# Attention with relative positions: raw position products one natural tile earlier, and two of eight subtractions of the maximum on ScalarE

**Trace summary.** How to read it: one execution, slowest core, us unless ns; L and a number is a source line. 1 busy time by engine, 2 the same in 40 slices (tenths; PEclk the granted TensorE clock), 3 DMA queues, 4 the chain that set the end, 5 groups by cost and what they waited for, 6 DMA issues and landing times. The chain is left out here.

```text
span 812.8 us, 17568 instructions
## 1 busy us (share of the span) xinstructions
PE 725.4 (89%) x5638; PEld 502.1 (62%) x5701; DVE 637.2 (78%) x1613; ACT 489.9 (60%) x906; POOL 402.6 (50%) x684
## 2 busy tenths in 40 slices
PE   6346799999999999999999999999886889999995
PEld 3235566666666666666666666665535758989884
DVE  4835899999999998999999999999916485565565
ACT  5521377666776676767766776676563664455563
POOL 8356557765677566756775677564201820000004
PEclk9759899999999999999999999999997699999999
DMA  6668788768877787778777877786006000000001
GB/s 184 152 201 264 221 240 249 209 210 232 255 209 214 225 251 217 216 216 250 226 215 214 246 234 209 216 245 215 2 1 159 8 0 1 2 2 1 1 1 52
DMA packets 166857, 131.27 MB, mean 162 GB/s; under 512 B 13408, under 2 KB 156384, under 8 KB 166768
## 3 DMA queue, kind: packets, MB, share of 16 engines
q1 hardware_dynamic: 165936, 129.68, 53.9%
q0 software_dynamic: 256, 0.33, 0.2%
q10 hardware_dynamic: 576, 0.13, 0.1%
HBM read 89.02 MB, written 40.83 MB: 160 GB/s over the span
## 5 line engine op out<-in xcount | busy, mean ns | idle before, releaser
L827 ACT ACTIVATE probs<-tps 128x512 f32<-128x512 f32 x512 | 278.4, 595 | 136.3 <-PE tps L735 77.8
L914 DVE TENSOR_REDUCE st<-nat 128x1 f32<-128x640 f32 (+1 forms) x256 | 217.4, 849 | 0.0
L654 POOL TENSOR_SCALAR fix<-cmask,raw 128x128 f32<-128x128 f32 x248 | 95.0, 401 | 167.2 <-ACT raw L853 167.2
L689 PE MATMUL nat<-kst,qst 126*128 126x192 bf16 (+7 forms) x1056 | 155.6, 271 | 21.1 <-DVE st L914 12.0
L910 DVE CUSTOM_DVE_ANT_0 near<-nat,skew 128x384 f32<-128x384 f32 (+1 forms) x256 | 131.5, 514 | 43.4 <-PE nat L702 23.6
L658 POOL TENSOR_TENSOR raw<-raw,fix 128x1024 f32<-128x1024 f32 x62 | 146.4, 2361 | 5.2
L771 PE MATMUL pv<-probs,vst 128*32 128x512 f32 x1024 | 137.2, 608 | 4.9 <-ACT probs L827 0.8
L925 DVE TENSOR_SCALAR near<-near,m_hat 128x384 f32<-128x384 f32 (+1 forms) x256 | 130.5, 551 | 0.0
L735 PE MATMUL tps<-ident,near 128*128 128x128 f32 x704 | 130.3, 274 | 0.0
L689 PEld LDWEIGHTS nat<-kst,qst 126*128 126x128 bf16 x1056 | 78.1, 97 | 82.6 <-issue 73.5
L728 PE MATMUL tps<-qst,kst 128*128 128x512 bf16 (+3 forms) x449 | 123.3, 297 | 3.6 <-ACT probs L827 1.0
(11 more groups left out here) (189 smaller groups left out, 957.2 us busy)
## 6 DMA issues: line engine op xcount, KB each, us to landing
skew_ring<-raw SPq DMA_DIRECT2D x64, 512.0 KB, 3.8
skew<-skew_ring SPq DMA_DIRECT2D x32, 1024.0 KB, 6.7
pskew<-skew_ring SPq DMA_DIRECT2D x64, 512.0 KB, 5.8
kst<-kparts SPq DMA_DIRECT2D x32, 96.0 KB
skew_ring<-zeros SPq DMA_DIRECT2D x1, 2048.0 KB
kst<-kparts SPq DMA_DIRECT2D x32, 64.0 KB
qparts<-probs SPq DMA_DIRECT2D x6, 256.0 KB, 3.2
kparts<-probs SPq DMA_DIRECT2D x6, 256.0 KB, 4.3
```

The source lines that it names most:

```text
L654: last = nc.gpsimd.tensor_scalar(fix[:, t, :], mask[:], r[:, kind, t, col:col + 1], 0.0, ALU.mult, ALU.add)
L689: nc.tensor.matmul(o[:, at:at + c1 - c0], q[0:M_ROW, t * P:(t + 1) * P], k[0:M_ROW, side, c0:c1], start=at // QH not in started, stop=Fals ...
L827: nc.scalar.activation(probs[:, n, :], tps[n % 2][:], ACT.Exp, scale=SCALE).then_inc(exp_done, 1)
L914: nc.vector.reduce_max(st[:, t, 1:2], nat[t % 2][:, hi - lo:T], AX_X).then_inc(far_done, 1)
```

**Starting point.**

| quantity | value |
|---|---|
| median of 3 runs | 811.95 us (808.68 to 814.42) |
| the profiled execution, its time | 814.49 us |
| the profiled execution, its span | 812.8 us |
| PE busy | 725.4 us (89%) |
| DVE busy | 637.2 us (78%) |
| ACT busy | 489.9 us (60%) |
| POOL busy | 402.6 us (50%) |
| mean granted TensorE clock | 0.958 |

**Reference program.**

```python
scores = jnp.einsum('bhqd,bhkd->bhqk', Q, K) * scale
c2p = jnp.einsum('bhqd,shd->bhqs', Q, pos_key) * scale
c2p = jnp.take_along_axis(c2p, rel_pos[None, None, :, :], axis=-1)
p2c = jnp.einsum('bhkd,shd->bhks', K, pos_query) * scale
p2c = jnp.take_along_axis(p2c, p2c_pos[None, None, :, :], axis=-1)
scores = scores + c2p + jnp.swapaxes(p2c, -1, -2)
probs = jax.nn.softmax(scores, axis=-1)
ctx = jnp.einsum('bhqk,bhkd->bhqd', probs, V)
...
x = _layernorm(x + attention(x))
x = _layernorm(x + ffn(x))
```

**Patch.** The four raw groups stand behind natural tiles 1, 2, 3 and 4 in place of 2, 3, 4 and 5, on TensorE and ScalarE alike. On ScalarE the copy of the maximum's row (`mrow`, with its transfer) goes ahead of the two exponentials of its step. VectorE subtracts the maximum from near tiles 0 to 5 only, in steps 0 to 2; ScalarE does tile 6 in step 3 and tile 7 in step 4, between the exponentials and the raw copy of that step. A semaphore, `sub_act`, counts the two: TensorE waits for it ahead of the near tiles concerned, and VectorE ahead of writing the next `m_hat`.

```diff
-        RAW_AT = {2: 0, 3: 1, 4: 2, 5: 3}
+        RAW_AT = {1: 0, 2: 1, 3: 2, 4: 3}
...
-        SUB_AT = {0: (0, 1), 1: (2, 3), 2: (4, 5), 3: (6, 7)}
+        SUB_AT = {0: (0, 1), 1: (2, 3), 2: (4, 5)}
+
+        SUB_ACT = {3: 6, 4: 7}
+        ON_DVE = NT - len(SUB_ACT)
...
-                pe.wait_ge(sub_done, NT * u + min(NT, kt + 2))
+                pe.wait_ge(sub_done, ON_DVE * u + min(ON_DVE, kt + 2))
+                if kt + 2 > ON_DVE:
+                    pe.wait_ge(sub_act, (NT - ON_DVE) * u + min(NT, kt + 2) - ON_DVE)
...
         def _(act):
             for s in slots():
                 for t in range(NT):
+                    if t == MT_AT and unit(s - 1):
+                        u = s - 1
+                        act.wait_ge(mT_done, u + 1)
...
+                        nc.scalar.activation(mrow[:], misc_b[0:2 * NT, 0:P], ACT.Copy).then_inc(m_copied, 1)
...
                         nc.scalar.activation(probs[:, n, :], tps[n % 2][:], ACT.Exp, scale=SCALE).then_inc(exp_done, 1)
-                    if t == MT_AT and unit(s - 1):
...
+                    if t in SUB_ACT and unit(s - 1):
+                        u, i = s - 1, SUB_ACT[t]
+                        act.wait_ge(m_hat_done, u + 1)
+                        lo, hi = near_cols(i)
+                        g = near[u % 2][:, i, lo - (i - 1) * P:hi - (i - 1) * P]
+                        nc.scalar.activation(g, g, ACT.Identity, bias=m_hat[:, i:i + 1]).then_inc(sub_act, 1)
...
                     v.wait_ge(m_done, s + 1)
+                    if s >= 1:
+                        v.wait_ge(sub_act, (NT - ON_DVE) * s)
 
                     nc.vector.tensor_tensor(m_hat[:], mparts[:, 0, :], mparts[:, 1, :], ALU.add).then_inc(m_hat_done, 1)
```

More of the change, by code:

```diff
@@ L484, in attention @@
         xb_done = sem("xb_done")
-        m_hat_done, sub_done = sem("m_hat_done"), sem("sub_done")
+        m_hat_done, sub_done, sub_act = sem("m_hat_done"), sem("sub_done"), sem("sub_act")
         t_done, exp_done = sem("t_done"), sem("exp_done")
@@ L813, in _ @@
                 for t in range(NT):
+                    if t == MT_AT and unit(s - 1):
+                        u = s - 1
+                        act.wait_ge(mT_done, u + 1)
+                        if u >= 1:
+                            act.wait_ge(m_rows, 16 * u)
+                        nc.scalar.activation(mrow[:], misc_b[0:2 * NT, 0:P], ACT.Copy).then_inc(m_copied, 1)
+                        act.wait_ge(m_copied, u + 1)
+                        act.dma_start(qst[u % 4][M_ROW:T_ROWS, :].rearrange("r (t c) -> r t c", c=P), mrow[:])\
+                            .then_inc(m_rows, 16)
                     u, tiles = t_tiles(s, t)
```

**Predicted.** The prediction took TensorE to bound the attention stage narrowly. Saving its 0.30 us wait in 32 slots, 9.6 us, took 811.95 us to 802.3 us; it predicted 802 us, range 794 to 811.

**Outcome.** Faster: a run takes 1.0% less time than it did.

Over 11 runs each, the kernel took 813.16 us before and 804.33 us after (medians). The ratio is 0.9899 with a 95% interval of 0.9883 to 0.9916, so the change makes the kernel faster by 8.2 us (6.8 to 9.5; this is the ratio taken of 813.16 us, the medians alone differ by 8.8 us). The range of the prediction holds the time, and its 802 us is 2.3 us too low.

What follows compares the result with a forecast made beforehand.

Steps and rivals of the forecast that it cites:

- TensorE bounds the stage, narrowly, and waits 0.30 us a slot: Attention stage, 200 to 300 us: TensorE busy 96.68 of 100 us, waiting 0.30 us per slot at natural tile 3.
- The idle time that the prediction read off: TensorE in each slot of about 16.3 us: idle about 0.54 us; with all of it gone, near 795 us.
- VectorE's first pair is held by GpSimd's long subtraction: Near tiles 0 and 1: VectorE's pair takes 2.12 us, other pairs 0.73, finishing only after GpSimd's long subtraction.
- The raw products one tile earlier bring that subtraction out of the way, and VectorE gains 2.1 us a slot: GpSimd's chain moves about 2.7 us forward, long subtraction ending before the first pair; VectorE gains 1.4 plus 0.7 us.
- ScalarE's two subtractions take 0.7 us off VectorE, which is not on the path: One pair of subtractions goes to ScalarE: VectorE gains 0.7 us; only TensorE's 0.30 us wait lies on the path.
- ScalarE has room for it: ScalarE takes on about 0.8 us per slot for the subtractions and has some 4.8 us idle.
- The way to a slower end: ScalarE's subtractions precede raw copies and exponentials; TensorE's score banks free later: 0.77 us lost against 0.30 won, 827 us.
- The sum, 0.30 us times 32: Whole kernel: TensorE's 0.30 us wait saved in each of 32 slots, 9.6 us, giving 802.3 us.

**Why the prediction was right in time and wrong in its account.**

The main cause: before, a ring through GpSimd set the length of a slot (one turn of the attention loop), and TensorE lost 16.33 - 15.87 = 0.46 us in each. A raw copy starts GpSimd's chain of corrections. The chain's last instruction, the second long subtraction (2.36 us), held VectorE's first pair of subtractions until it ended. Natural tile 3 (a score product of TensorE) stood behind that pair, and the raw product (a position product) that starts the next chain stood behind tile 3. The change gets back 0.3 us of the 0.46: the raw products moved alone made the rest of the ring shorter by 0.26 us and GpSimd's chain longer by 0.14 us, and with ScalarE's subtractions on top the chain is 0.18 us shorter again.

The runs that show it: with only one of GpSimd's sixteen short instructions left out, and every other engine's work as before, the slot fell from 16.35 to 16.04 us on average and the kernel ran at 0.9898 of the time before. With only VectorE's pairs moved one step later, behind GpSimd's instruction, it ran at 0.9872, though no engine had less to do. The whole change ran at 0.9899.

Point by point:

- **TensorE bounds the stage, narrowly, and waits 0.30 us a slot.** Half right. TensorE's own pace is 15.87 us, and slots of 16.33 us were set by the ring. The size was read from the wait that the matmuls show; the distance from natural tile 2 to 3 fell from 1.96 to 1.48 us, so the place cost 0.48 us. The idle time that the prediction read off (0.54 us a slot) is not a measure of it either: about 0.2 us of it, by estimate, are gaps where matmul records are missing from the trace before. Nor does a full busy share mean that nothing is lost, as the records of neighbouring matmuls overlap (after the change natural tile 1 is 0.60 us from 403.90 us, and the next matmul starts at 404.33 us). The Trainium skill, "Trainium Kernel Development and Optimization", section "Performance Expectations", calls matmul busy time a bad metric for how close a kernel is to roofline, because matmuls are pipelined. The trace agrees: with ScalarE's two subtractions as the only change, TensorE was busy 99.87 of 100 us, though a slot took 16.05 us and not 15.87.
- **VectorE's first pair is held by GpSimd's long subtraction.** Right. With that subtraction written as eight short ones the pair took 0.98 us in place of 2.12 us.
- **The raw products one tile earlier bring that subtraction out of the way, and VectorE gains 2.1 us a slot.** This step failed. The long subtraction did come earlier, by 2.0 us against natural tile 0 (2.7 us were forecast), and the first pair fell to 0.68 us. But the prediction did not look at what stands in the new place. The subtraction now holds the first instruction of the negated maximum, 1.53 us in place of 0.17 us, and TensorE waits for that at the transposition. VectorE's busy time fell by 19.6 us, 0.61 us a slot. With the raw products moved alone (and the copy of the maximum's row with them; no run separates the two), the kernel ran at 0.9966: 0.3%, where the prediction put nearly all of the gain.
- **ScalarE's two subtractions take 0.7 us off VectorE, which is not on the path.** As work of VectorE it is not: on top of the moved pairs, giving tiles 6 and 7 to ScalarE changed nothing (0.9872 with and without). Yet alone it ran at 0.9922, the larger part of the gain, by a way that the prediction didn't see. VectorE's last pair had run beside GpSimd's first eight short instructions, which took 3.05 us with it and 2.83 us without. Without it GpSimd's chain fell by 0.29 us and the slot by 0.28 us; with the raw products moved as well, by 0.18 us and 0.17 us.
- **ScalarE has room for it.** Right, with a size that was off: the two took 0.62 and 0.51 us (0.8 us in all was forecast). The way to a slower end, exponentials that come late for TensorE, didn't show: the wait of TensorE's weight loads for an exponential went from 4.0 to 0.2 us between 200 and 520 us.
- **The sum, 0.30 us times 32.** 9.6 us against 8.2 us measured. The size held by luck, because two errors met: 0.48 us were won at natural tile 3, and 0.16 us lost at the transposition of the maximum. From natural tile 1 to the first probability product it was 410.03 - 408.53 = 1.50 us before and is 405.56 - 403.90 = 1.66 us after.

The two parts together (0.9899) are about what each brings alone (0.9966 and 0.9922, product 0.9889). What is left in the kernel after is 16.03 - 15.87 = 0.16 us a slot, at the negated maximum.

**What to carry to other kernels.**

When an engine off the path seems to have much idle time (GpSimd idled 5.3 us a slot), follow its chain once round the loop: if the slot less the chain is the same number in several kernels, as here in four (5.32 us, with chains of 10.62 to 11.03 us), the chain closes a ring and every tenth of a microsecond of it counts. VectorE and GpSimd held each other up here, so look at what an instruction will stand beside when it is moved: the same change can win at one place and lose at the next. Moving VectorE's short instructions behind GpSimd's long one changed two lines and was worth at least as much (0.9872) as moving work to another engine and the raw products with it (0.9899).

**What the runs showed of the hardware.**

Which of VectorE's instructions GpSimd holds up was not expected. Beside the long subtraction, a pair of float32 subtractions within SBUF took 2.12 us in place of 0.68, and an instruction with two SBUF inputs on 8 columns 1.53 us in place of 0.17. The maximum over a PSUM tile was not held:

```profile
403.27 2.36 POOL L658 TENSOR_TENSOR raw<-raw,fix 128x1024 f32<-128x1024 f32 x1
...
404.55 0.82 DVE L914 TENSOR_REDUCE st<-nat 128x1 f32<-128x640 f32 x1
```

That is the kernel before; 0.82 us is what the maximum takes elsewhere too (0.81 us at 399.43). The maximum over 16 columns in SBUF wasn't held either: after the change it took 0.17 us at 402.77 us, within GpSimd's subtraction. The Trainium skill, "SBUF — State Buffer", section "Who interferes with whom", says that VectorE and GpSimd share a pair of SBUF ports by a lock that is held for a whole instruction, that `tensor_scalar` in a two-port mode takes part in it, as does an instruction with two SBUF inputs beside one of GpSimd that reads SBUF, and that `tensor_reduce` on trn2 doesn't. The trace agrees on all three by their times, 2.12, 1.53 and 0.17 us; it doesn't show which mode the subtractions ran in. With the long instruction written as eight short ones a pair took 0.98 us. It works the other way too: GpSimd's eight short instructions took 2.83 us with no pair of VectorE's subtractions beside them, 2.93 to 3.08 us beside one pair, and 3.26 us beside two (the raw products moved alone).

Splitting GpSimd's instruction had its own price: eight of 128 columns took 3.35 to 3.53 us near 400 us (3.77 us as eight times the mean of 0.471 us), one of 1,024 columns 2.36 us.
